# Shared-head output product one step later, gathered rows weighed by ScalarE and added by GpSimd, masked attention begun three steps sooner

## The edit

In the shared heads, the output product and the addition to x of a block are done one step later (in step k for block k-1). In the mixture, ScalarE multiplies a gathered block by its weight in place, GpSimd adds it to x, and VectorE takes only the statistics, one place later. The masked attention joins three steps sooner (`join` 22 in place of 25), the hardware loop of the shared heads is unrolled, and two waits of TensorE are split to suit.

```diff
@@ masked attention, TensorE
                 if t.k == FIRST:
+                    pe.wait_ge(lead.qk_ready, 2 * NG - 2)
+                if t.k == 1 - 2 * FA:
                     pe.wait_ge(lead.qk_ready, 2 * NG)
...
-            joined_steps(pe, lead, lead and lead.pe, emit, FIRST, LOOPS, LAST, handed)
+            def lead_emit(t):
+                if t.reg is None and t.k == lead.join + 2:
+                    pe.wait_ge(xnT_ready, 1)
+                lead.pe(t)
+            joined_steps(pe, lead, lead_emit, emit, FIRST, LOOPS, LAST, handed)
@@ shared heads
-    FG, AHEAD, BEGUN = 3, 3, 14
-    FIRST, LAST, LOOPS = -2 * FG - 1, B + 1, [(BEGUN, BEGUN + At.STEPS)]
+    FG, AHEAD, BEGUN = 3, 3, 16
+    FIRST, LAST, LOOPS = -2 * FG - 1, B + 1, []
@@ shared heads, VectorE: behind the probabilities, ahead of scores plus bias
+        if t.has(1, B):
+            dve.wait_ge(y_made, t.batch(1, 0))
+            xb = row(x_sb, t.batch(1, -1))
+            nc.vector.tensor_tensor(xb, ps_xy[:, GT:GT + D], xb, ALU.add).then_inc(x_done, 1)
...
-        if t.has(0, B - 1):
-            dve.wait_ge(y_made, t.batch(1, 1))
-            xb = row(x_sb, t.batch(1, 0))
-            nc.vector.tensor_tensor(xb, ps_xy[:, GT:GT + D], xb, ALU.add).then_inc(x_done, 1)
@@ shared heads, TensorE: behind the transposes of the probabilities
+        if t.has(1, B):
+            pe.wait_ge(o_ready, t.batch(1, 0))
+            need(pe, x_done, t.batch(1, -1))
+            for j in range(2):
+                last = nc.tensor.matmul(ps_xy[:, GT:GT + D], oT[:, j, :], wo[:, j * D:(j + 1) * D], start=j == 0, stop=j == 1)
+            last.then_inc(y_made, 1)
...
-        if now:
-            pe.wait_ge(o_ready, t.batch(1, 1))
-            need(pe, x_done, t.batch(1, 0))
-            for j in range(2):
-                last = nc.tensor.matmul(ps_xy[:, GT:GT + D], oT[:, j, :], wo[:, j * D:(j + 1) * D], start=j == 0, stop=j == 1)
-            last.then_inc(y_made, 1)
...
-    return Lead(..., FIRST, LOOPS, LAST, 2 * NG - 2 * FG - 1, BEGUN, ...)
+    return Lead(..., FIRST, LOOPS, LAST, 2 * NG - 2 * FG - 4, BEGUN, ...)
@@ mixture, GpSimd
+        def add_mixed(b):
+            pool.wait_ge(y_out, unit_of(b) + 1)
+            for choice in range(2):
+                n = 2 * b + choice
+                pool.wait_ge(weighed, n + 1)
+                need(pool, mixed, n)
+                nc.gpsimd.tensor_tensor(row(x_sb, b), row(x_sb, b), gathered[n % GATHERS][:], ALU.add).then_inc(mixed, 1)
...
-                if b == h * HALF_B + 9:
+                if b == h * HALF_B + MOMENTS_AT[h]:
                     finish(2 * h)
...
                     if n >= 2:
-                        pool.wait_ge(loaded[(n - 2) % GATHERS], 16 * ((n - 2) // GATHERS + 1))
+                        pool.wait_ge(loaded[choice], 16 * b)
                     need(pool, mixed, n - GATHERS + 1)
                     pool.indirect_dma_start(gathered[n % GATHERS][:], None, y_dram[h], ...)
+                if b >= h * HALF_B + 2:
+                    add_mixed(b - 2)
+            for b in range((h + 1) * HALF_B - 2, (h + 1) * HALF_B):
+                add_mixed(b)
@@ mixture, VectorE: at each former place of mix(b), now take_mixed(b - 1)
-        def mix(b):
-            dve.wait_ge(y_out, unit_of(b) + 1)
-            for choice in range(2):
-                n = 2 * b + choice
-                dve.wait_ge(loaded[n % GATHERS], 16 * (n // GATHERS + 1))
-                if choice == 1:
-                    dve.wait_ge(mixed, n)
-                nc.vector.scalar_tensor_tensor(row(x_sb, b), gathered[n % GATHERS][:], weight[:, choice, b:b + 1], row(x_sb, b), ALU.mult, ALU.add).then_inc(mixed, 1)
+        def take_mixed(b):
             dve.wait_ge(mixed, 2 * b + 2)
             nc.vector.bn_stats(stats[:, b, :], row(x_sb, b)).then_inc(stats_taken, 1)
@@ mixture, ScalarE: at each former place of mix(b)
+        def weigh(b):
+            act.wait_ge(weights_ready, b // HALF_B + 1)
+            for choice in range(2):
+                n = 2 * b + choice
+                act.wait_ge(loaded[choice], 16 * (b + 1))
+                nc.scalar.activation(gathered[n % GATHERS][:], gathered[n % GATHERS][:], ACT.Identity, scale=weight[:, choice, b:b + 1]).then_inc(weighed, 1)
```

More of the change, by code:

```diff
@@ L1341, in pe_early @@
             last.then_inc(qk_made, 1)
-    return Lead(pool_step, dve_step, act_step, pe_step, act_early, pe_early, FIRST, LOOPS, LAST, 2 * NG - 2 * FG - 1, BEGUN, rstd_ready, qk_ready, biased, pT_ready, v_ready, o_ready, x_done)
+    return Lead(pool_step, dve_step, act_step, pe_step, act_early, pe_early, FIRST, LOOPS, LAST, 2 * NG - 2 * FG - 4, BEGUN, rstd_ready, qk_ready, biased, pT_ready, v_ready, o_ready, x_done)
 MG = 4
@@ L2033, in sparse_experts @@
     y_stored = [sem(f"y_stored{p}") for p in range(RING)]
-    loaded = [sem.keep(f"gathered{p}") for p in range(GATHERS)]
+    loaded = [sem.keep(f"gathered{choice}") for choice in range(2)]
+    weights_ready, weighed = sem("weights_ready"), sem("weighed")
     mixed, stats_taken, moments_ready, var_ready, rstd_ready = sem("mixed"), sem("stats_taken"), sem("moments_ready"), sem("var_ready"), sem("rstd_ready")
@@ L2045, in sparse_experts @@
     LEAD_TURNS = {B - 6: 3, B - 4: 5, B - 2: 7}
+    MOMENTS_AT = (11, 12)
     LEAD_FRONT, ONE_TURN = (LEAD_UNIT, LEAD_UNIT + 6), LEAD_UNIT
@@ L2158, in pool_rest @@
                     if n >= 2:
-                        pool.wait_ge(loaded[(n - 2) % GATHERS], 16 * ((n - 2) // GATHERS + 1))
+                        pool.wait_ge(loaded[choice], 16 * b)
                     need(pool, mixed, n - GATHERS + 1)
-                    pool.indirect_dma_start(gathered[n % GATHERS][:], None, y_dram[h], bass.IndirectOffsetOnAxis(index[:, choice, b:b + 1], 0)).then_inc(loaded[n % GATHERS], 16)
+                    pool.indirect_dma_start(gathered[n % GATHERS][:], None, y_dram[h], bass.IndirectOffsetOnAxis(index[:, choice, b:b + 1], 0)).then_inc(loaded[choice], 16)
+                if b >= h * HALF_B + 2:
+                    add_mixed(b - 2)
+            for b in range((h + 1) * HALF_B - 2, (h + 1) * HALF_B):
+                add_mixed(b)
             if h == 0:
                 finish(1)
-        for k in range(max(LEAD_TURNS.values()) + 1, ahead.steps().stop):
+        for k in range(max(LEAD_TURNS.values()) + 1, LEAD_MIX + HALF_B):
             ahead.lead.pool(At(None, k))
         finish(3)
+        for k in range(LEAD_MIX + HALF_B, ahead.steps().stop):
+            ahead.lead.pool(At(None, k))
         pool.wait_ge(rstd_ready, 4)
@@ L2249, in route_map @@
         did(nc.vector.reciprocal(total[:, these], total[:, these]))
-        did(nc.vector.tensor_tensor(weight[:, :, these], best[:, :, these], total[:, these].unsqueeze(1).to_broadcast([S, 2, HALF_B]), ALU.mult))
+        nc.vector.tensor_tensor(weight[:, :, these], best[:, :, these], total[:, these].unsqueeze(1).to_broadcast([S, 2, HALF_B]), ALU.mult).then_inc(weights_ready, 1)
     def dve_logits(dve):
@@ L2340, in dve_rest @@
                 route_map(dve, 1)
-            if (u - MIX_FROM) % MIX_EACH == 0 and 0 <= u - MIX_FROM < MIX_EACH * HALF_B:
-                mix((u - MIX_FROM) // MIX_EACH)
+            if (u - MIX_FROM) % MIX_EACH == 0 and 0 < u - MIX_FROM <= MIX_EACH * HALF_B:
+                take_mixed((u - MIX_FROM) // MIX_EACH - 1)
             if u == LEAD_FRONT[0]:
@@ L2352, in dve_rest @@
             ahead.lead.dve(At(None, k))
-            if 0 <= k - LEAD_MIX < HALF_B:
-                mix(HALF_B + k - LEAD_MIX)
+            if 0 < k - LEAD_MIX <= HALF_B:
+                take_mixed(HALF_B + k - LEAD_MIX - 1)
         dve.wait_ge(moments_ready, B)
@@ L2407, in act_rest @@
                 route_squash(act, 1)
+            if (u - MIX_FROM) % MIX_EACH == 0 and 0 <= u - MIX_FROM < MIX_EACH * HALF_B:
+                weigh((u - MIX_FROM) // MIX_EACH)
             for front, at in enumerate(LEAD_FRONT):
@@ L2413, in act_rest @@
             ahead.lead.act(At(None, k))
+            if 0 <= k - LEAD_MIX < HALF_B:
+                weigh(HALF_B + k - LEAD_MIX)
     def pe_front(pe, t):
```

## The program it belongs to

```python
# layer 0, mixture: w holds two weights per token
shared = jax.nn.silu(xt @ sg_w.T) * (xt @ su_w.T) @ sd_w.T
routed = jnp.einsum('th,teh->th', w, y)
x = x + shared + routed
# layer 1, shared heads: 16 heads, keys and values averaged to 4
attn = jax.nn.softmax(scores + gbias)
out = jnp.einsum('bhns,bhsd->bhnd', attn, gv)
x = x + jnp.tile(out.transpose(0, 2, 1, 3).reshape(B, N, KV_HEADS * D_HEAD), (1, 1, G)) @ Wo.T
# layer 1, masked cross-attention
energy = jnp.where(mask == 0, -10000000000.0, q @ k.T / math.sqrt(HEAD_DIM))
x = x + (softmax(energy) @ v) @ Wo.T + bo
```

## Where the time went without the edit

| what | value |
|---|---|
| median of three runs | 1132.57 us (1129.94 to 1147.23) |
| profiled execution | 1134.41 us, its span 1132.6 us |
| PE busy | 1006.6 us (89%) |
| DVE busy | 896.2 us (79%) |
| ACT busy | 676.6 us (60%) |
| POOL busy | 629.7 us (56%) |
| mean granted TensorE clock | 0.951 |
| chain that ended last | PE 49%, DVE 24%, issue 13%, DMA 5%, POOL 4% |

### Profiler output for the unedited kernel

How to read it: one execution, slowest core, us unless ns; L and a number is a source line. 1 busy time by engine, 2 the same in 40 slices (tenths; PEclk the granted TensorE clock), 3 DMA queues, 4 the chain that set the end, 5 groups by cost and what they waited for, 6 DMA issues and landing times.

```text
span 1132.6 us, 33895 instructions
## 1 busy us (share of the span) xinstructions
PE 1006.6 (89%) x10494; PEld 704.4 (62%) x10494; DVE 896.2 (79%) x2462; ACT 676.6 (60%) x1737; POOL 629.7 (56%) x956
## 2 busy tenths in 40 slices
PE   3799999899988979999988788878999999878997
PEld 2466666566656868777675556654666655655775
DVE  5588899888896688888997887764788877658896
ACT  1277777777776434555445656742666666546774
POOL 8757778876675376603345453157567752334553
PEclk9999999999999589999998999995999999779999
DMA  5765677975685011323331002025545640044550
GB/s 146 178 139 125 127 154 164 176 150 136 140 184 148 10 46 68 117 80 93 86 85 42 21 26 56 1 42 123 120 110 128 130 105 17 22 182 150 186 185 29
DMA packets 81460, 119.69 MB, mean 106 GB/s; under 512 B 16720, under 2 KB 62704, under 8 KB 80288
## 3 DMA queue, kind: packets, MB, share of 16 engines
q1 hardware_dynamic: 66704, 85.24, 31.6%
q0 software_dynamic: 9472, 27.27, 8.0%
q10 hardware_dynamic: 5136, 5.31, 2.3%
HBM read 80.75 MB, written 36.18 MB: 103 GB/s over the span
## 4 chain that ended last, share of the span: by engine, by line
PE 49%; DVE 24%; issue 13%; DMA 5%; POOL 4%; ACT 2%; SPq 1%; DVEq 1%; POOLq 0%; ACTq 0%
PE heads_ps_pv L990 4%; PE cross_ps_max L958 4%; PE heads_ps_max L968 4%; PE cross_ps_max L968 4%; DVE heads_neg_max L770 3%; PE cross_ps_pv L990 3%; DMA QK<-heads_qk_parts 3%; PE experts_ps_gu L2456 3%; DVE experts_hidden L1742 2%; PE experts_ps_gu L2457 2%; DVE x_sb L2309 2%; PE experts_ps_gu L2458 2%; PE cross_ps_out L1315 2%; PE heads_ps_out L1052 2%; PE experts_ps_y L2477 2%
## 5 line engine op out<-in xcount | busy, mean ns | idle before, releaser
L770 DVE TENSOR_REDUCE heads_neg_max<-heads_ps_max 128x4 f32<-128x512 f32 x256 | 169.2, 680 | 36.4 <-PE heads_ps_max L968 34.3
L844 ACT ACTIVATE heads_E<-heads_ps_exp 128x512 f32<-128x512 f32 x256 | 150.0, 603 | 24.1 <-PE heads_ps_pv L990 19.4
L770 DVE TENSOR_REDUCE cross_neg_max<-cross_ps_max 128x4 f32<-128x512 f32 x128 | 86.6, 683 | 38.2 <-PE cross_ps_max L968 37.5
L968 PE MATMUL heads_ps_max<-QK 48*128 48x128 bf16 x1024 | 102.1, 224 | 11.0 <-DMA QK<-heads_qk_parts 7.3
L2161 POOL DMA_INDIRECT experts_gathered<-experts_y_dram,experts_index x64 | 62.5, 977 | 79.7 <-DMA experts_y_dram<-experts_y_sb 46.2
L972 PE MATMUL heads_ps_exp<-QK 50*128 50x128 bf16 x1024 | 103.0, 222 | 0.0
L2384 ACT ACTIVATE experts_act_out<-experts_ps_gu 128x256 f32<-128x256 f32 x110 | 42.4, 385 | 92.7 <-PE experts_ps_gu L2458 91.9
L844 ACT ACTIVATE cross_E<-cross_ps_exp 128x512 f32<-128x512 f32 x128 | 76.5, 599 | 34.7 <-PE cross_ps_exp L972 18.3
L968 PEld LDWEIGHTS heads_ps_max<-QK 48*128 48x128 bf16 x1024 | 58.4, 96 | 52.4 <-issue 19.1
L1601 POOL TENSOR_TENSOR experts_hidden_lo<-experts_hidden,experts_hidden_hi 128x512 fp32r<-128x512 f32 x32 | 46.9, 1466 | 70.9 <-ACT experts_hidden_hi L1828 70.9
L990 PE MATMUL heads_ps_pv<-heads_E,heads_V 128*32 128x128 f32 x2048 | 84.8, 285 | 0.0
(11 more groups left out here) (323 smaller groups left out, 3221.3 us busy)
## 6 DMA issues: line engine op xcount, KB each, us to landing
experts_share<-experts_cT_dram SPq DMA_DIRECT2D x7, 2304.0 KB, 8.5
heads_qk_parts<-heads_parts POOLq DMA_DIRECT2D x32, 384.0 KB, 4.7
QK<-heads_qk_parts SPq DMA_DIRECT2D x64, 192.0 KB
QK<-heads_qk_parts SPq DMA_DIRECT2D x64, 128.0 KB
cross_qk_parts<-cross_parts POOLq DMA_DIRECT2D x16, 384.0 KB, 4.3
QK<-cross_qk_parts SPq DMA_DIRECT2D x32, 192.0 KB
experts_xs_dram<-load_stats SPq DMA_DIRECT2D x26, 192.0 KB, 3.1
experts_xs<-experts_xs_dram SPq DMA_DIRECT2D x78, 64.0 KB
```

What stands on the lines that cost most here:

```text
L770: nc.vector.tensor_reduce(neg_max[:, half, heads.start:heads.stop], ps_max[:, u % 2, :].rearrange("q (h k) -> q h k", h=HU), AX.X, ALU.max ...
L844: nc.scalar.activation(E[:, half, heads.start:heads.stop, :], ps_exp[:, u % 2, :].rearrange("k (h q) -> k h q", h=HU), ACT.Exp, scale=scal ...
L968: last_max = nc.tensor.matmul(ps_max[:, u % 2, i * S:(i + 1) * S], QK[q_of][rows, 0, h, max_of], QK[q_of][rows, 1, h, max_of], start=not m ...
```

## Expected

It took TensorE and VectorE, handing work to each other, as the bound, with TensorE's own work remaining. Savings of 4 + 11 + 2 + 5.5 + 5 = 27.5 us gave 1105 us, 8 in 10 between 1086 and 1122.

## Timing with the edit

Run time went down by 3.5%.

The changed kernel takes 1099.14 us (median of 4, 1097.27 to 1101.16) beside 1138.67 us for the kernel before in the same comparison: a ratio of 0.9653, 95% interval 0.9598 to 0.9707. It is faster by about 3.5%. The profiled execution took 1101.16 us, its span is 1099.2 us. Two of the profiles read further down, those of the kernel with the sums put back on VectorE and of the one with the early start alone, are of slow executions, over 1.5% above the fastest of the same kernel, so whole kernels are compared by the ratios and these two profiles are read by stretches only.

What follows compares the result with a forecast made beforehand.

Steps and rivals of the forecast that it cites:

- summed 27.5 us: Whole kernel: 4 (mixture) + 11 (mixing shared-head steps) + 2 (steps behind) + 5.5 (idle before masked scores) + 5 (low clock).
- booked 4 us for the mixture: Mixture with mixing, 533.5 to about 600 us: TensorE idles 2.3 in 20, 7.7 us, of which 4 are won.
- count only its idle time: From the mixture's second half to the masked attention's opening: TensorE's own work remains, so only its idle time can go.
- 13 us (11 while mixing, 2 behind): Shared heads: 11 of 15 us TensorE idle in mixing steps to 682.3 us, 2 more in later steps without sums.
- Two engines waiting for each other: Mixture's second half to masked attention's opening: no engine fills it alone; TensorE and VectorE hand work to each other.
- the loop within a shared-head step: Shared heads: the change cuts the loop from oT's copy to VectorE's addition, for which both engines wait; no separate size.
- 10.5 us booked: Before and behind the first masked score: beginning three steps sooner saves 5.5 us of idle time and 5 of low clock.
- 5.5 us booked: First QK copy (747.98) to first masked score (768.83 us): TensorE idles 5.5 of 16 us, all of which goes.
- The low clock (5 us booked): Behind the first masked score: TensorE runs 12.24 us at a granted clock of 0.60; this partly goes, 5 us.
- The feared lag of GpSimd: GpSimd's gathers and additions: lagging 0.6 us per block, VectorE's statistics wait 32 times, giving 1152 us; slower 0.05.

## Review

### Why the prediction was right, and where its sizes were off

The prediction was 1105 us with a range of 1086 to 1122; the kernel took 1099.14 us. It foresaw that all three parts pay, and it summed 27.5 us, taken off a first median of 1132.57 us. Measured against the runs of the kernel before in the comparison (1138.67 us), the gain is 39.5 us, and between the two profiled executions 33 us.

**The main cause is the load taken off VectorE.** With the 64 weighted sums moved to ScalarE and GpSimd, and beside that only the shared heads' hardware loop unrolled and two waits of TensorE split, the kernel took 1113.80 us, a ratio of 0.978: about 25 us. With everything but that it took 1113.79 us beside the full change's 1099.14. The mean over the four pairs of kernels that differ in the sums alone is 1.7% or about 20 us. The stretch from the first gather to the first shared-head score is 67.6 to 68.0 us in the four kernels with the sums moved and 75.2 to 75.4 us in the four without, so there it is this part alone. VectorE did not wait for a gathered row in that stretch before, so it is VectorE's work that went, and not a wait of its own: in the expert layers' matmuls TensorE waited for VectorE 5.4 us in 16 places before, and 1.2 us in 3 after. A step of the shared heads that also mixes rows took 5.01 to 5.09 us in the four kernels with the sums on VectorE and 4.32 to 4.40 in the four without (mean of twelve steps), some 11 us over the 16 steps.

**Its price in the mixture was set too low.** The prediction took TensorE's idle time as all that could be won, held its busy time for fixed, and booked 4 us for the mixture; it gave 7.2. TensorE's idle time did fall by 4.5 us (8.1 to 3.6). But its busy time fell as well, from 67.11 to 64.44 us for 375 matmuls in both, at a clock of 1.00 in both. So "count only its idle time" was the step that was off. The single matmuls did not get shorter: those of the second expert layer took 326 and 281 ns on average before and 323 and 281 after, and counts times means add up to some 124 us in both. That is far more than the busy time, so the records overlap, and they overlap more in the changed kernel; with the sums alone moved the busy time was 64.11 us too. For the shared heads the same count gave 13 us (11 while mixing, 2 behind). First to last score came out 12.8 us shorter, and that although the early start works against it: with the old start kept, the stretch is another 3.4 us shorter (132.9 us), so the two parts together gave 16.2.

**Two engines waiting for each other was true, but cutting that wait gave little where rows are mixed.** The prediction said that TensorE and VectorE both wait for the loop within a shared-head step, from VectorE's copy of oT (the heads' output) over TensorE's output product to VectorE's addition to x, and counted cutting it among what shortens the mixing steps. Before, VectorE waited 23.3 us for the product in 32 places; after, nothing waits for it. Yet with the product alone moved one step, the kernel took 1131.59 us (ratio 0.9942), and with the product alone put back 1105.69: 6 to 7 us. Much of the waiting had only moved: VectorE waited for TensorE's transposes of the probabilities 0.8 us in 2 places before, 12.9 us in 14 with the product alone moved, and 15.8 us in 15 after. With the sums on VectorE a mixing step took 5.09 us before and 5.03 with the product moved, where one step in four ran in part at a granted clock of 0.50; without the sums it took 4.40 us with the product in its old place and 4.33 after. Part of the 6 to 7 us lies in the steps behind, which mix no rows: six of them took 4.23 us each with the product in its old place and 4.08 with it moved, the sums moved and the start the old one in both.

**The early start of the masked attention did what was said: 10.5 us booked, about 13 measured.** The way of the first queries and keys through GpSimd and two DMAs now runs beside the shared heads, and the gap between the last shared-head score and the first masked score is 10.0 in place of 19.4 us. With the old start put back the kernel took 1109.37 us, and with nothing but the early start 1125.36 (ratio 0.988); the mean over the four pairs of kernels that differ in the start alone is 1.1% or 13 us. TensorE's idle time in that gap fell from 7.2 to 2.7 us, which is 4.5 of the 5.5 us booked for it. The low clock (5 us booked) is the less certain half. In all four kernels with the old start the granted clock fell to 0.50, which is 1.2 GHz, beside the first masked score or up to some 10 us ahead of it, and the masked scores took 181.7 to 184.0 us; in three of four with the early start it stayed at 1.00, and they took 174.7 to 175.8. The fourth fell as well and took 184.3 us, so an early start does not make the clock safe; each kernel has one profile, and what decides in that fourth case stays open. The Trainium skill ("TensorE: Matmul & The Clock Gate", Part 1: The HAM clock gate) puts the throttled clock at half of the full one; the 0.50 here agrees.

**The feared lag of GpSimd did not come.** The prediction's way to slower was that GpSimd, with additions between its gathers, falls behind and VectorE's statistics wait for it 32 times. They waited 3 times, 2.6 us in all; an addition on GpSimd took 462 ns at the median and the weighing on ScalarE 400 ns. The Trainium skill ("Perfetto Trace Analysis", Optimizing Scalar/DVE Operations) says that work may go from a saturated VectorE to ScalarE or even GpSimd, and warns that between VectorE and GpSimd it might not help, since they share a read port. Here it helped: from the first gather to the first shared-head score VectorE was busy 68.25 of 75.2 us before and 58.66 of 68.0 after, and the slowest of the 64 additions on GpSimd took 732 ns.

The range held the time, and the predicted value lies 6 us above it. Half of that nearness is luck: taken off the median of the comparison, 1138.67 us, the same sum would have come out 12 us above the measured time, as the parts together gave more than was booked.

### What to carry to other kernels

When two engines alternate, look first for work that the fuller one does for no reason of its own, and give it to engines with room: here 22.4 us of VectorE's work was worth about 20 us, and taking a visible wait of 23.3 us out of the loop was worth 6 to 7, with 15 us of waiting more at another place. TensorE's busy time in a profile is no floor for such a stretch (67.11 us became 64.44 for the same matmuls), so an estimate from idle time alone can come out too low. And compare stretches between landmarks, not spans: the same untouched work ended anywhere from 516.9 to 534.6 us.

### What the runs showed of the hardware that was not expected

The low clock lasts although TensorE works. In the kernel before, ten microseconds at a time around and behind the first masked score:

```profile
760.00:770.00 10.00, 6.70 (x46) 4.13 (x47) 3.23 (x11) 2.43 (x6) 8.82 (x17) 0.94 0.69 143
770.00:780.00 10.00, 9.58 (x44) 4.88 (x43) 5.27 (x11) 1.47 (x4) 8.82 (x17) 0.50 0.68 142
780.00:790.00 10.00, 9.51 (x58) 4.35 (x56) 5.08 (x12) 2.32 (x6) 5.87 (x11) 0.50 0.55 108
790.00:800.00 10.00, 10.00 (x119) 5.63 (x117) 5.48 (x10) 5.17 (x12) 3.74 (x6) 0.69 0.50 118
```

TensorE is shown busy for 95% and more of the time at a clock of 0.50 for some 20 us. Just ahead of that it was busy 6.70 of 10 us at a clock of 0.94. In the kernel with the sums moved, the early start and the product in its old place, the clock fell to the same level behind a stretch of 7.37 of 10 us:

```profile
730.00:740.00 10.00, 7.37 (x58) 5.28 (x57) 6.01 (x19) 4.72 (x15) 8.97 (x16) 1.00 0.62 127
740.00:750.00 10.00, 8.62 (x58) 4.45 (x55) 6.19 (x14) 2.06 (x5) 6.80 (x14) 0.84 0.24 64
750.00:760.00 10.00, 9.54 (x51) 4.90 (x49) 5.36 (x14) 1.86 (x5) 4.11 (x8) 0.50 0.59 127
```

And with the early start alone the clock held at 1.00 through stretches of 6.67 and 8.19 busy in 10. So in these profiles nearly the same busy share, 6.70 and 6.67 of 10 us, went ahead of a fall in one kernel and of none in another. A second point: a weighed sum took VectorE one operation of 350 ns, and split over ScalarE and GpSimd it takes 400 and 462 ns; more engine time in all, and still the better place.
